# Query stage with three row buffers, rows normalised two groups ahead, and the first context and the cross weights split on GpSimd

## The diff under test

There are three buffers of rows and two each of the statistics and of the normalised rows. Group 0's rows come by four loads, and VectorE takes the statistics of each as it lands; the query weights are loaded from ScalarE's queue; a first square root on ScalarE runs before there is data. TensorE projects group 0 before it transposes group 1. VectorE normalises group g+2 while group g is projected; the loop over groups is unrolled on all engines. The last group is stored in four slices. The low parts of the cross weights and of the first context are made on GpSimd during the query stage, after ScalarE's high parts behind groups 1, 3 and 5; the cross stage's constants are loaded there too, so that the cross stage begins with the keys' matmuls.

```diff
+        self.ct_hi, self.ct_lo = m.sb("ct_hi0", [P, KT, C], F32R), m.sb("ct_lo0", [P, KT, C], F32R)
+        self.neg_ident, self.key_bias = m.sb("neg_ident", [HPT, HPT]), m.sb("key_bias", [P, KT])
+        self.consts_in = m.sem("consts_in")
+        self.ct_hi_done, self.ct_lo_done = m.sem("ct_hi_done"), m.sem("ct_lo_done")
...
+ROW_BUFS = 3
+SPLIT_CROSS, SPLIT_COLUMNS = (1, 3), 5
...
-        rows = m.sb("rows", [S, GB, D])
-        stats, moments = m.sb("stats", [S, GB, 6]), m.sb("moments", [S, GB, 2])
-        std, rstd = m.sb("std", [S, GB]), m.sb("rstd", [S, GB])
-        normed = m.sb("normed", [S, GB, D])
+        rows = [m.sb(f"rows{i}", [S, GB, D]) for i in range(ROW_BUFS)]
+        stats = [m.sb(f"stats{i}", [S, GB, 6]) for i in range(2)]
+        moments = [m.sb(f"moments{i}", [S, GB, 2]) for i in range(2)]
+        std, rstd = [m.sb(f"std{i}", [S, GB]) for i in range(2)], [m.sb(f"rstd{i}", [S, GB]) for i in range(2)]
+        normed = [m.sb(f"normed{i}", [S, GB, D]) for i in range(2)]
+        primed = m.sb("primed", [P, 1])
...
-            sp.dma_start(rows[:], x_groups[0]).then_inc(rows_in, 16)
-            sp.dma_start(w_raw[:], wq.rearrange("(k p) n -> p k n", p=P)).then_inc(loaded, 16)
-            sp.dma_start(bias[:], bq.rearrange("(k p) -> p k", p=P), allow_slow_non_contiguous=True).then_inc(loaded, 16)
-            sp.dma_start(ident[:], ident_dram).then_inc(shared.ident_in, 16)
...
             def load(g):
-                sp.wait_ge(normed_ready, g)
-                sp.dma_start(rows[:], x_groups[g]).then_inc(rows_in, 16)
...
+                if g >= ROW_BUFS:
+                    sp.wait_ge(normed_ready, g - ROW_BUFS + 1)
+                sp.dma_start(rows[g % ROW_BUFS][:], x_groups[g]).then_inc(rows_in[g % ROW_BUFS], 16)
+
+            def load_first():
+                for n in range(GB):
+                    sp.dma_start(rows[0][:, n, :], x_groups[0, :, n, :]).then_inc(first_in[n], 16)
+
+            def store_last():
+
+                g = GROUPS - 1
+                for k in range(KT):
+                    sp.wait_ge(q_hi_ready, g * KT + k + 1)
+                    sp.wait_ge(q_lo_ready, g * KT + k + 1)
+                    for part, tile in enumerate((q_hi[g % 2], q_lo[g % 2])):
+                        dst = q_parts[part].rearrange("(k p) n -> p k n", p=P)
+                        sp.dma_start(dst[:, k, g * GS:(g + 1) * GS], f32(tile[:, k, :])).then_inc(stored[g % 2], 16)
+
...
+            load_first()
+            sp.dma_start(ident[:], ident_dram).then_inc(shared.ident_in, 16)
             load(1)
+            sp.dma_start(bias[:], bq.rearrange("(k p) -> p k", p=P), allow_slow_non_contiguous=True).then_inc(bias_in, 16)
             load(2)
             for n, w in enumerate((wk, wv)):
                 sp.dma_start(cross_raw[n][:], w.rearrange("(k p) n -> p k n", p=P)).then_inc(cross_in[n], 16)
             shared.load_columns(sp, context, 0)
-            all_groups(sp, body)
-            for odd in range(2):
-                sp.wait_ge(stored[odd], 16 * GROUPS)
+            sp.dma_start(cross_w.neg_ident[:], neg_ident_dram).then_inc(cross_w.consts_in, 16)
+            sp.dma_start(cross_w.key_bias[:], bk.rearrange("(k p) -> p k", p=P), allow_slow_non_contiguous=True
+                         ).then_inc(cross_w.consts_in, 16)
+            for g in range(GROUPS - 1):
...
+                store(g)
+            store_last()
+            sp.wait_ge(stored[0], 16 * GROUPS)
+            sp.wait_ge(stored[1], 16 * GROUPS + 32 * (KT - 1))
...
+        @block.gpsimd
+        def _(pool):
+
+            for n in range(2):
+                pool.wait_ge(cross_w.hi_done, n + 1)
+                if n:
+                    pool.wait_ge(cross_w.lo_done, n)
+                pool.tensor_tensor(cross_w.lo[n][:], cross_raw[n][:], cross_w.hi[n][:], ALU.subtract
+                                   ).then_inc(cross_w.lo_done, 1)
+            pool.wait_ge(cross_w.lo_done, 2)
+            for k in range(KT):
+                pool.wait_ge(cross_w.ct_hi_done, k + 1)
+                pool.tensor_tensor(cross_w.ct_lo[:, k, :], shared.columns[:, k, :], cross_w.ct_hi[:, k, :],
+                                   ALU.subtract).then_inc(cross_w.ct_lo_done, 1)
...
-            STEPS = GB + GB + 1
-
-            def normalise(g, follows=True):
+            STEPS = GB + GB
+
+            def statistics(g):
+                at = g % 2
                 step = Tally(dve_step, g * STEPS)
-                dve.wait_ge(rows_in, g * 16 + 16)
+                if g:
+                    dve.wait_ge(rows_in[g % ROW_BUFS], (g // ROW_BUFS if g % ROW_BUFS == 0 else g // ROW_BUFS + 1) * 16)
...
+            def normalise(g):
+                at = g % 2
                 dve.wait_ge(act_std, g + 1)
-                step.done(dve.reciprocal(rstd[:], std[:]))
-                step.wait(dve)
-                if follows:
-                    dve.wait_ge(turned_ready, g * KT)
+                dve.reciprocal(rstd[at][:], std[at][:]).then_inc(rstd_ready, 1)
+                dve.wait_ge(rstd_ready, g + 1)
+                if g >= 2:
+                    dve.wait_ge(turned_ready, (g - 1) * KT)
...
+            statistics(0)
+            normalise(0)
             dve.wait_ge(w_split, 1)
             dve.tensor_tensor(w_lo[:], w_raw[:], w_hi[:], ALU.subtract).then_inc(w_split, 1)
-            split_rows(0, 0)
+            split_rows(0)
+            statistics(1)
             normalise(1)
-
-            def split_cross(n):
-                dve.wait_ge(cross_w.hi_done, n + 1)
-                dve.tensor_tensor(cross_w.lo[n][:], cross_raw[n][:], cross_w.hi[n][:], ALU.subtract
-                                  ).then_inc(cross_w.lo_done, 1)
-
-            all_groups(dve, body, split_cross)
+            dve.wait_ge(bias_in, 16)
+            statistics(2)
+            split_rows(1)
+            normalise(2)
+            split_queries(0)
+            for g in range(1, GROUPS):
+                if g + 1 < GROUPS:
+                    split_rows(g + 1)
+                if g + 2 < GROUPS:
+                    statistics(g + 2)
+                    normalise(g + 2)
+                split_queries(g)
...
+            act.dma_start(w_raw[:], wq.rearrange("(k p) n -> p k n", p=P)).then_inc(wq_in, 16)
             act.wait_ge(eps_set, 1)
+            act.activation(primed[:], eps[:], ACT.Sqrt).then_inc(primed_done, 1)
...
+            def split_columns():
+                act.wait_ge(shared.columns_in, 16)
+                for k in range(KT):
+                    act.activation(cross_w.ct_hi[:, k, :], shared.columns[:, k, :], ACT.Copy
+                                   ).then_inc(cross_w.ct_hi_done, 1)
+
+            roots(0)
+            act.wait_ge(wq_in, 16)
+            act.activation(w_hi[:], w_raw[:], ACT.Copy).then_inc(w_split, 1)
+            split_rows(0)
+            roots(1)
+            act.wait_ge(bias_in, 16)
+            roots(2)
+            split_rows(1)
+            split_queries(0)
+            for g in range(1, GROUPS):
+                if g + 1 < GROUPS:
+                    split_rows(g + 1)
+                if g + 2 < GROUPS:
+                    roots(g + 2)
+                split_queries(g)
+                if g in SPLIT_CROSS:
+                    split_cross(SPLIT_CROSS.index(g))
+                if g == SPLIT_COLUMNS:
+                    split_columns()
...
             turn(0)
             pe.wait_ge(w_split, 2)
-            all_groups(pe, body)
+            project(0)
+            pe.wait_ge(xt_lo_ready, KT)
+            turn(1)
+            for g in range(1, GROUPS):
+                if g + 1 < GROUPS:
+
+                    pe.wait_ge(xt_lo_ready, (g + 1) * KT)
+                    turn(g + 1)
+                project(g)
...
-        neg_ident = m.sb("neg_ident", [HPT, HPT])
-        key_bias = m.sb("key_bias", [P, KT])
-        ct_hi = [m.sb(f"ct_hi{i}", [P, KT, C], F32R) for i in range(2)]
-        ct_lo = [m.sb(f"ct_lo{i}", [P, KT, C], F32R) for i in range(2)]
+        neg_ident, key_bias = cross_w.neg_ident, cross_w.key_bias
+        ct_hi = [cross_w.ct_hi, m.sb("ct_hi1", [P, KT, C], F32R)]
+        ct_lo = [cross_w.ct_lo, m.sb("ct_lo1", [P, KT, C], F32R)]
...
-            sp.dma_start(neg_ident[:], neg_ident_dram).then_inc(consts_in, 16)
-            sp.dma_start(key_bias[:], bk.rearrange("(k p) -> p k", p=P), allow_slow_non_contiguous=True).then_inc(consts_in, 16)
...
-            split_columns(0, 0)
-            pool.wait_ge(ct_lo_done, KT)
...
-            for k in range(KT):
-                emit("split", k, 0, -1, 1)
...
-            pe.wait_ge(consts_in, 32)
```

More of the change, by code:

```diff
@@ L129, with stage_queries @@
 GS = GB * S
-def stage_queries(nc, shared, cross_w, x, wq, bq, ident_dram, q_parts, context, wk, wv):
+ROW_BUFS = 3
+SPLIT_CROSS, SPLIT_COLUMNS = (1, 3), 5
+def stage_queries(nc, shared, cross_w, x, wq, bq, ident_dram, q_parts, context, wk, wv, bk, neg_ident_dram):
     with ExitStack() as ctx:
@@ L151, in stage_queries @@
```

(91 more changed lines are left out.)

11 lines of the change are left out of this document (4 added, 7 removed).

## What the kernel has to compute

```python
x = x + tanh(g_xattn) * cross_attention(layernorm(x), ctx)      # 32 batches, 100 rows, 512 wide; 722 context rows
x = x + tanh(g_ffn) * masked_self_attention(layernorm(x))
# in cross_attention, 16 heads of 32:
qh = (q @ wq + bq); kh = (k @ wk + bk); vh = (v @ wv + bv)       # q = layernorm(x), k = v = ctx
scores = softmax(einsum('bhqd,bhkd->bhqk', qh, kh)); attn = einsum('bhqk,bhkd->bhqd', scores, vh)
return concat(attn) @ wo + bo
```

## Baseline

| what | before |
| --- | --- |
| time, median of 3 (lowest to highest) | 2800.49 us (2797.81 to 2806.04) |
| the profiled execution: its own time, and its span | 2798.39 us, 2796.6 us |
| TensorE matmuls busy | 2628.1 us (94% of the span) |
| VectorE busy | 1826.2 us (65%) |
| ScalarE busy | 1334.5 us (48%) |
| GpSimd busy | 369.3 us (13%) |
| mean granted TensorE clock | 0.965 of full speed |
| DMA | 379.87 MB, mean 136 GB/s |

### Profiler output for the unedited kernel

One profiled execution on the slowest core, in us unless ns is written; L12 is line 12 of the kernel. 1 busy time (PEld: TensorE's weight loads), 2 busy tenths in 40 slices (PEclk: granted clock), 3 DMA queues, 4 the chain that ended last, 5 costly groups with the idle time before them and its releaser, 6 DMA issues. The chain is left out here.

```text
span 2796.6 us, 48205 instructions
## 1 busy us (share of the span) xinstructions
PE 2628.1 (94%) x17376; PEld 2354.7 (84%) x17376; DVE 1826.2 (65%) x2869; ACT 1334.5 (48%) x2994; POOL 369.3 (13%) x274
## 2 busy tenths in 40 slices
PE   5789999999999999999999999999949999589999
PEld 5779988999889998899988999889937777478887
DVE  6546677666776667766677666776646667346665
ACT  2335444554445554455544555445424444245554
POOL 0030111101111011110111101111023333100000
PEclk9899999999999999999999999999869999769999
DMA  5545554445544555445554455544349999888982
GB/s 173 181 120 124 125 121 122 110 122 125 124 122 110 125 124 122 121 109 124 124 122 121 108 124 123 125 122 102 71 132 198 191 191 198 164 167 189 194 186 76
DMA packets 367916, 379.87 MB, mean 136 GB/s; under 512 B 127950, under 2 KB 275310, under 8 KB 367726
## 3 DMA queue, kind: packets, MB, share of 16 engines
q1 hardware_dynamic: 317134, 358.18, 54.4%
q10 hardware_dynamic: 50592, 19.06, 3.4%
HBM read 162.57 MB, written 72.57 MB: 84 GB/s over the span
## 5 line engine op out<-in xcount | busy, mean ns | idle before, releaser
L644 DVE TENSOR_TENSOR c_parted<-c_prob,c_parted 128x600 fp32r<-128x600 f32 x512 | 401.1, 783 | 442.5 <-ACT c_prob L585 442.5
L581 ACT ACTIVATE c_parted<-c_pair 128x600 fp32r<-128x600 f32 x512 | 343.9, 672 | 358.6 <-PE c_pair L723 358.5
L630 DVE TENSOR_REDUCE c_peak<-c_pair 100x1 f32<-100x724 f32 x512 | 450.4, 906 | 32.8 <-PE c_pair L705 21.7
L527 POOL TENSOR_TENSOR c_ct_lo<-e_stage,c_ct_hi 128x722 fp32r<-128x722 f32 x128 | 224.2, 1752 | 1704.9 <-ACT c_ct_hi L556 1704.9
L723 PE MATMUL c_pair<-c_q_stack,c_k_stack 100*128 100x100 f32 (+1 forms) x3072 | 388.5, 263 | 0.0
L89 PE MATMUL c_work<-c_ct_hi,w_wk_hi 128*128 128x362 f32 (+1 forms) x1024 | 368.2, 360 | 19.8 <-POOL c_ct_lo L527 15.7
L723 PEld LDWEIGHTS c_pair<-c_q_stack,c_k_stack 100*128 100x128 f32 (+1 forms) x3072 | 376.8, 188 | 4.1
L737 PE MATMUL c_mix<-c_parted,c_v 128*66 128x200 f32 (+1 forms) x3072 | 377.7, 259 | 0.8 <-DVE c_q_stack L635 0.7
L563 ACT ACTIVATE c_v<-c_work 128x512 fp32r<-128x512 f32 x192 | 115.5, 602 | 482.7 <-PE c_work L91 482.7
L585 ACT ACTIVATE c_prob<-c_pair 128x600 f32<-128x600 f32 x512 | 341.2, 666 | 0.0
L737 PEld LDWEIGHTS c_mix<-c_parted,c_v 128*66 128x66 f32 (+1 forms) x3072 | 329.9, 139 | 13.5 <-DVE c_q_stack L635 0.8
(11 more groups left out here) (162 smaller groups left out, 4154.0 us busy)
## 6 DMA issues: line engine op xcount, KB each, us to landing
c_k_stack<-c_k_hi SPq DMA_DIRECT2D x1024, 90.2 KB, 2.2
e_stage<-in_ctx SPq DMA_DIRECT2D x32, 1444.0 KB, 6.3
c_k_stack<-c_k_lo SPq DMA_DIRECT2D x512, 90.2 KB, 2.2
c_q_stack<-q_parts ACTq DMA_DIRECT2D x186, 100.0 KB, 3.1
mix_parts<-c_mixed SPq DMA_DIRECT2D x64, 200.0 KB, 3.2
r_parts<-mix_parts SPq DMA_DIRECT2D x50, 256.0 KB, 4.1
s_q_stack<-qk_parts SPq DMA_DIRECT2D x16, 800.0 KB
s_k_stack<-qk_parts SPq DMA_DIRECT2D x16, 800.0 KB
```

The lines of the kernel that those rows point to most:

```text
L527: pool.tensor_tensor(ct_lo[odd][:, k, :], columns[:, k, :], ct_hi[odd][:, k, :], ALU.subtract).then_inc(ct_lo_done, 1)
L581: act.activation(parted[i % PR][:, :, 0, :].rearrange("p (a t) s -> p a t s", a=2), logits, ACT.Exp).then_inc(exp_hi_done, 1)
L630: dve.tensor_reduce(peak[:, i:i + 1], pair[i % 2][0:S, :, 0:HALF], AX.XY, ALU.max).then_inc(peak_done, 1)
L644: dve.tensor_tensor(p[:, :, 1, :], prob[i % 2][:], p[:, :, 0, :], ALU.subtract).then_inc(p_lo_done, 1)
```

## Timing with the edit

The kernel now needs 1.2% less time.

The changed kernel takes 2771.76 us (median of 4 runs, 2751.66 to 2775.66) against 2801.9 us for the kernel before (4 runs, the three from above and one more): a ratio of 0.9884, 95% interval 0.9852 to 0.9915; the medians lie 30 us apart. The profiled execution took 2773.05 us, with a span of 2771.2 us.

A forecast was written before the change was run, and what follows sets the result against it. No engine is full in the query stage: one row buffer chains load, statistics, normalisation and transposes. Gains of 16 + 2 + 3 + 6.4 + 1, about 28 us, give 2772 us, 8 times in 10 between 2762 and 2784 us.

The forecast's parts named there:

- TensorE's waits for normalised rows in the query stage: Query stage: 37.6 us in 8 waits, 22.1 us of them attackable; 16 us go, about 4 and 2 us stay.
- The fill: Start of the query stage: the first 15.5 us mostly stay; split first load and primed square root give some 2 us.
- Three row buffers and the new order: Query stage: together they attack 22.1 us of waits; group 0's split rows, ready at 19.6 us, were projected only at 30.96 us.
- The end of the stage: Last projection matmul to the cross stage's first issue: 8.0 us; storing in slices leaves about 5 us, a gain of 3.
- The start of the cross stage: First issue to first key matmul: 6.9 us falls to some 0.5, gaining 6.4; about 1 us more as keys skip GpSimd pauses.
- Work on GpSimd free of charge: Query stage: the subtractions moved to GpSimd run beside a projection and should cost nothing.
- The way to the other side, a stage bound by DMA: Query stage: 24.3 MB at 166 GB/s takes 146 us, ending near 151 instead of 136; kernel about 2808 us; no separate chance.
- Behind the first keys everything just moves forward.: Cross stage after its first key matmuls and all later stages: everything only shifts earlier, with no further gain or loss counted.

## Review

### Why the prediction was right

The forecast was 2772 us, a gain of 28 us, and the first comparison gave 2771.76 us. The main cause of the measured gain is the one that was named: the single buffer of rows tied each group's load to the normalisation of the group before, and with three buffers groups of 400 rows follow each other every 10.2 to 10.6 us instead of every 13.0 to 13.9 us. The last matmul of the query projection came at 106.95 us instead of 128.22 us. Putting one buffer back into the changed kernel moved it to 127.02 us, and three buffers alone in the old kernel moved it to 108.68 us. In TensorE's idle time up to there, which fell from 37.6 to 19.0 us, these two experiments weigh 14.3 and 13.3 us; the rest of their 20.1 and 19.5 us is busy time, since TensorE ran for longer or shorter at the lower level of its clock. The second cause is the start of the cross stage, which was on the path: with its constants and its first split put back there, the stretch from the last projection matmul to the first store of softmax sums (behind the cross stage's first batch) took 112.0 us instead of 100.6 us. Point by point:

- **TensorE's waits for normalised rows in the query stage.** Behind the first wait, the fill, there were 22.1 us of such waits. The prediction took 16 us of them away, leaving 4 us around the transposes of groups 1 and 2 and 2 us for row loads that queue behind the weights and the context. Measured: 5.6 us of idle time stayed (19.0 us in all less the 13.4 us fill), so 16.5 us went. Of what stayed, 3.75 us stand ahead of group 2, as named; 1.29 us, for group 0's split rows, were not named. The 2 us for late row loads were never paid: from group 1 on VectorE waits for no load.
- **The fill.** Some 2 us were given for the split first load and the primed square root; the first transposes start at 13.44 instead of 15.54 us, 2.1 us. The two were not tried apart.
- **What the sum left out.** The last projection matmul came 21.3 us earlier, against 18 us by the two terms above, and these gave 18.6 us. The other 2.6 us are TensorE's busy time: the same 512 instructions took 88.3 us instead of 90.9 us, with fewer of them at the lower level of the clock, to which it fell after some of the waits. Second traces of the two kernels have 88.8 and 92.2 us. The prediction gave this nothing.
- **"Three row buffers and the new order".** The prediction named them together. The buffers did it; the order gained nothing. With group 1 transposed first, as before, the last projection matmul came at 105.46 us, no later than the changed kernel's 106.95 us: TensorE idled 1.4 us more, and was busy 2.9 us less because the wait ahead of group 2 and the slow stretch behind it were gone.
- **The end of the stage.** Storing the last group in slices was to leave 5 of 8.0 us; it left 4.6 us (106.95 to 111.56), a gain of 3.4 us against 3. All five traces with slices have 4.6 us there, the three without 8.0 to 9.0 us.
- **The start of the cross stage.** 6.4 us and about 1 us were forecast; from the stage's first issue to the first key matmul it went from 6.9 to 0.2 us, and from there to the first store of sums from 97.0 to 95.8 us: 6.7 and 1.3 us, and in the second traces 6.7 and 2.9 us. Put back, the start cost 11 us, 3.3 us of them in matmuls that ran at a lower clock, so its worth in place is 8 to 10 us.
- **Work on GpSimd free of charge.** Each low part of a cross weight took 4.6 us on GpSimd, within one group's projection, and held nobody up; on VectorE it took 2.3 us and, in the old kernel with three buffers, delayed one group by 2.09 us. The row in the changed kernel's timeline, and the one in that of the old kernel with three buffers (start, us, instruction, idle before):

```profile
49.28 4.62 POOL L232 TENSOR_TENSOR w_wk_lo<-q_wk_raw,w_wk_hi 128x2048 fp32r<-128x2048 f32 x1 [48.82 <-ACT w_wk_hi L330]
```

```profile
39.58 2.29 DVE L266 TENSOR_TENSOR w_wk_lo<-q_wk_raw,w_wk_hi 128x2048 fp32r<-128x2048 f32 x1 [1.17 <-ACT w_wk_hi L307]
```

  The Trainium skill, "GPSIMD Engine Reference", section "Elementwise — side-by-side cycle accounting", measures an addition of 2048 elements at 4497 ns there and 2293 ns on VectorE; the trace agrees to within 3%, for a subtraction.

- **The way to the other side, a stage bound by DMA.** The prediction's strongest rival let the query stage move its 24.3 MB at the 166 GB/s of one early stretch, which made the kernel 2808 us. It did not come: up to the first key matmul the changed kernel moved 219 GB/s at a DMA share of 0.68. Windows of the two kernels up to their first key matmul, before and then after (length, busy us (x) of PE, PEld, DVE, ACT, POOL, granted clock, DMA share, GB/s):

```profile
0.00:143.16 143.16, 90.92 (x513) 88.35 (x513) 80.37 (x174) 42.93 (x80) 3.74 (x7) 0.93 0.56 175
```

```profile
0.00:111.75 111.75, 88.28 (x513) 86.71 (x513) 75.78 (x171) 43.25 (x81) 16.54 (x11) 0.97 0.68 219
```

  The rate of an early stretch was what the waits let the queues move, not what they could move. The Trainium skill, "DMA: Bandwidth & Descriptors", section "Rules for kernel authors", advises to issue a DMA early, compute, and wait for it late; the trace agrees, VectorE's waits for rows falling from 31.6 to 6.5 us.

- **"Behind the first keys everything just moves forward."** Over two pairs of traces this holds in the mean: from the first store of sums to the end both kernels take 2551 to 2552 us. In a single pair it does not. The changes above add up to 32.7 us at that store, 5 us more than the 28 us forecast. In the first pair the stages behind gave 7.3 us of that back (2563.7 us against 2556.4), so the match to within 1 us is partly luck. A second comparison of the same two kernels gave 2746.57 against 2789.7 us, a gain of 43 us; the intervals of the two ratios overlap only at 36 to 41 us. Of that the change's own code shows 32.7 and 33.7 us in two pairs of traces.

Open stays where the last few us come from. The cross stage's next 30 batches take 1745.3 to 1746.3 us in all five traces that have the first context's tiles allocated with the cross weights, and 1748.7 to 1749.8 us in the three that have them in the cross stage; that the cross stage's start was put back did not change this. It is worth some 3.5 us, which with the 32.7 and 33.7 us reaches 36 to 37 us. Where the tiles lie, or another difference of the programs, was not tried apart.

### What to carry to other kernels

Before counting what an early stage may gain, find the chain that closes on itself: here load, statistics and normalisation through one buffer, 13 us a group beside 10.3 us of matmuls and transposes. Free the buffer first, and price each further rearrangement by what the next engine still waits for; an order that starts the matmuls 8 us earlier was worth nothing, as the next group's rows were not ready sooner. A wait removed can also shorten the work behind it: here busy time of TensorE went with the waits, 2.6 us in the change and 5.8 and 6.2 us in the two experiments on the buffers, where less of it ran at the lower clock. A gain of one per cent is best read at a landmark right behind the edited code, and the total time only over many runs.

### What the runs showed of the hardware that was not expected

- TensorE's clock in stages far behind an edit moved the time by as much as the edit's terms. The same last batch of the cross stage took 50.2 us at a granted clock of 0.66 and 38.4 us at 0.95, in two executions of the kernel before. The rows and self-attention stages of the changed kernel took 778.9 and 755.2 us; TensorE's busy time is 12.2 us of this difference, and the rest is not explained. Behind the first store of sums eight traces range from 2535.7 to 2563.7 us.
- The 16 transposes of a group, too, take 1.54 to 1.57 us at the higher level of the clock and 2.90 us at the lower (1.2 of 2.4 GHz); in the changed kernel they fall to 2.90 us after the wait of 3.75 us (granted clock 0.50 from 33.86 to 36.40 us), and stay at 1.56 us after waits of 0.27 us. The length of the wait does not settle it: in the kernel before they took 1.59 us after 2.61 us and 2.90 us after 2.86 us, and with the cross stage's start put back 1.77 us after 3.74 us.
- The granted clock read from the trace misses the start of the program: from 13.44 to 16.34 us in the changed kernel it is given as 1.00, and yet the transposes there take 2.90 us. There the length of like instructions tells the level.
- The ratio of the same two kernels was 0.9884 in one comparison and 0.9839 in another, and the kernel before had medians of 2801.9, 2786.0 and 2789.7 us in three.
